# Sums over slots by identity matmuls into a PSUM bank, in a graph-attention kernel

**Profiler page.** The page is one execution under the profiler, slowest core; times in us unless marked ns, Lnnn a source line. Parts: engine busy times, 40 slices in busy tenths (PEclk is TensorE's granted clock), DMA queues, the critical chain, the costliest instruction groups (busy, mean ns, idle before and its releaser), DMA issues. The chain is left out here.

```text
span 2229.1 us, 16984 instructions
## 1 busy us (share of the span) xinstructions
PE 1092.5 (49%) x4914; PEld 492.6 (22%) x4914; DVE 1745.4 (78%) x3440; ACT 769.8 (35%) x1289; POOL 1184.2 (53%) x1167
## 2 busy tenths in 40 slices
PE   2886887787678899301600243342424241514230
PEld 1223343333453333100200021111101110202110
DVE  5999999998649999999383555868595859586868
ACT  4663854635245555200300133222313132313220
POOL 2000000000047777777776777777777777777760
PEclk9898888888669999755855576666767575757665
DMA  8301121021345222211220233252524342425252
GB/s 290 135 1 38 39 8 39 1 8 38 46 43 100 73 73 71 54 14 41 76 45 13 42 100 124 74 165 62 167 73 156 80 160 67 160 68 168 63 140 70
DMA packets 142649, 177.40 MB, mean 80 GB/s; under 512 B 64154, under 2 KB 115292, under 8 KB 132956
## 3 DMA queue, kind: packets, MB, share of 16 engines
q1 hardware_dynamic: 86988, 88.84, 13.9%
q0 software_dynamic: 40768, 42.44, 11.3%
q10 hardware_dynamic: 14800, 45.04, 5.2%
HBM read 99.82 MB, written 76.40 MB: 79 GB/s over the span
## 5 line engine op out<-in xcount | busy, mean ns | idle before, releaser
L534 POOL DMA_INDIRECT KC<-node_dram,KB x1026 | 1052.2, 1026 | 937.5 <-DMA node_dram<-node_out 625.1
L757 PE MATMUL hidden_out<-XT,W 128*128 128x512 f32 x512 | 290.6, 675 | 554.9 <-ACT ARENA_A L977 554.0
L762 PE MATMUL hidden_out<-ARENA_A,W 128*128 128x512 f32 x512 | 267.3, 648 | 24.9 <-ACT ARENA_A L977 24.9
L977 ACT ACTIVATE ARENA_A<-hidden_out,b1c 128x512 f32<-128x512 f32 x256 | 174.2, 687 | 245.3 <-PE hidden_out L757 244.7
L757 PEld LDWEIGHTS hidden_out<-XT,W 128*128 128x128 f32 x512 | 98.5, 213 | 703.7 <-ACT ARENA_A L977 583.2
L1695 DVE TENSOR_TENSOR KB<-KC,MB 128x320 f32<-128x320 f32 x66 | 29.2, 483 | 193.6 <-DMA KC<-payload,slot_idx 193.0
L1052 ACT ACTIVATE TA<-KB 128x320 f32<-128x320 f32 x64 | 26.0, 438 | 432.9 <-DVE KB L1705 432.8
L980 ACT ACTIVATE ARENA_A<-hidden_out,b2c 128x512 f32<-128x512 f32 x128 | 87.9, 687 | 188.3 <-PE hidden_out L762 188.3
L1867 DVE SCALAR_TENSOR_TENSOR XG<-XT,KB,XG 128x128 f32<-128x128 f32 x512 | 144.1, 346 | 3.7
L1711 DVE TENSOR_TENSOR KA<-KC,TA 128x1280 f32<-128x1280 f32 x66 | 95.2, 1483 | 56.9 <-ACT TA L1052 55.9
L762 PEld LDWEIGHTS hidden_out<-ARENA_A,W 128*128 128x128 f32 x512 | 98.4, 207 | 183.2 <-ACT ARENA_A L977 103.7
(11 more groups left out here) (407 smaller groups left out, 2140.3 us busy)
## 6 DMA issues: line engine op xcount, KB each, us to landing
ye_dram<-ARENA_D ACTq DMA_DIRECT2D x32, 1024.0 KB, 4.0
XT<-ye_dram SPq DMA_DIRECT2D x32, 1024.0 KB, 13.0
KC<-node_dram,KB POOLq DMA_INDIRECT x1026, 2.5
payload<-XT SPq DMA_DIRECT2D x1, 11520.0 KB
payload<-KC SPq DMA_DIRECT2D x115, 90.0 KB, 1.9
XG<-x_dram SPq DMA_DIRECT2D x32, 256.0 KB, 10.8
out_dram<-XG ACTq DMA_DIRECT2D x32, 256.0 KB, 2.9
KA<-in_L_ffn_edge_index_dram SPq DMA_DIRECT2D x1, 2048.0 KB, 9.0
```

Of the source, the lines that this page charges most:

```text
L534: pool.indirect_dma_start(row_buf[h][:, t, :], None, node_dram, bass.IndirectOffsetOnAxis(ap=KB[:, col:col + 1].bitcast(I32), axis=0)).the ...
L757: last = pe.matmul(PF[i % 2][:, :], W1[:, m // 2, (m % 2) * P:(m % 2) * P + P], XT[:, n * CHUNK:(n + 1) * CHUNK], start=True, stop=True)
L762: last = pe.matmul(PF[i % 2][:, :], W2[:, 2 * m + kk, :], HH[:, 2 * m + kk, :], start=kk == 0, stop=kk == 1)
L977: act.activation(HH[:, m, :], PF[i % 2][:, :], ACT.Gelu, bias=b1c[:, m:m + 1]).then_inc(S["hid_out"], 1)
```

**Starting point.**

| | before |
|---|---|
| time, median of 3 (lowest to highest) | 2232.26 us (2231.24 to 2236.48) |
| profiled execution: its own time / span | 2230.75 us / 2229.1 us |
| busy: TensorE, VectorE, ScalarE, GpSimd | 1092.5, 1745.4, 769.8, 1184.2 us |
| first and last slot group's scores start (L1695) | 1283.2, 2200.9 us |
| VectorE waits for slot gathers from 1260 us on | 193.0 us in 20 waits |
| granted TensorE clock, mean of the span | 0.733 |

**Task.**

```python
e = leaky_relu(a_src[src] + a_dst[dst], 0.2)            # 4 heads
e_max = segment_max(e, dst, num_segments=M)
ee = exp(e - e_max[dst])
denom = segment_sum(ee, dst, num_segments=M)
alpha = ee / (denom[dst] + 1e-16)
agg = segment_sum(h[src] * alpha[:, :, None], dst, num_segments=M)   # 4 heads x 4 experts
scores = layernorm(agg + b_gat).mean(heads)             # top 2 of 4 experts, softmax: the gates
out = sum(g[..., None] * expert_i(x))                   # 128 -> 256 gelu -> 128, four experts
```

**Patch.** The products over slots are no longer folded by VectorE in its own group. TensorE adds them, eight slots at a time, through an identity matmul into the bank `MB[1]` (5 matmuls of 512 columns); VectorE reduces the bank's eight partial sums later, after the scores of the next group, or at once for the last group of a set. `run_max` moves out of `MB[1]` into SBUF. `slots_used` is signalled after products and denominators. TensorE's program interleaves the sums with the halves of an expert chunk. `sums` keeps the folds, for the loop over extra lists.

```diff
+        run_max_in = sb("run_max_in", [P, P * HEADS])
-        a_dst, run_max = (k[:, :].rearrange("p (l g) -> p l g", g=HEADS) for k in MB)
+        SUMMED = CHUNK // (NODES * HE)
+        each_product = prod.rearrange("p i (w k) f -> p (i w) (k f)", k=SLOTS)
+        a_dst, run_max = (k[:, :].rearrange("p (l g) -> p l g", g=HEADS) for k in (MB[0], run_max_in))
+        slot_sums = MB[1][:, :].rearrange("p (c k) -> p c k", c=NODES)
...
+            def sum_slots(n):
+
+                pe.wait_ge(S["products_ready"], n + 1)
+                for k in range(0, SLOTS, SUMMED):
+                    last = pe.matmul(slot_sums, ident[:, :], each_product[:, :, k * HE:(k + SUMMED) * HE],
+                                     start=k == 0, stop=k + SUMMED == SLOTS)
+                last.then_inc(S["slots_summed"], 1)
...
-            for n in range(FIRST_CHUNKS, FFN_CHUNKS):
-                experts(n)
+            chunks = iter(range(FIRST_CHUNKS, FFN_CHUNKS))
+            experts(next(chunks))
+            for n in range(NODE_GROUPS):
+                chunk = next(chunks, None) if n % 2 == 0 else chunk
+                if chunk is not None:
+                    (hidden_layers, back_to_rows)[n % 2](chunk)
+                sum_slots(n)
...
+            def denominators(cols, then):
+
+                for i in range(SHARED):
+                    last = red(by_set(den_now)[:, i, :, :], exps[i].rearrange("p (w k) g -> p w g k", k=SLOTS),
+                               AX.X, ALU.add)
+                then(last)
+                return tt(by_node(denom[:, cols, :]), by_node(denom[:, cols, :]), by_set(den_now), ALU.add)
+
+            def summed_by_pe(n):
+
+                cols = slice(n * NODES, (n + 1) * NODES)
+                dve.wait_ge(S["slots_summed"], n + 1)
+                link(red(sum_now, slot_sums.rearrange("p c (k f) -> p c f k", f=HE), AX.X, ALU.add))
+                link(tt(by_node(agg[:, cols, :]), by_node(agg[:, cols, :]), by_set(sum_now), ALU.add))
...
                     scores(slot_rows[h], cols, link).then_inc(S["e_ready"], 1)
+                    if n > groups[0]:
+                        summed_by_pe(n - 1)
                     dve.wait_ge(S["e_exp"], n + 1)
-                    sums(slot_rows[h], cols, link).then_inc(slots_used[h], 1)
+                    products(slot_rows[h], cols, link, "products_ready")
+                    denominators(cols, link).then_inc(slots_used[h], 1)
                     dve.wait_ge(slots_used[h], n // 2 + 1)
+                summed_by_pe(groups[-1])
```

More of the change, by code:

```diff
@@ L332, in program @@
             degree_ready starts_turned catch_up_ready slot_idx_ready e_ready e_exp
-            score_var score_std logits_ready logits_exp init_done""".split()
+            score_var score_std logits_ready logits_exp init_done products_ready slots_summed""".split()
         S = {n: sem(n) for n in names}
@@ L750, in _, with hidden_layers @@
             last_chunk()
-            def experts(n):
+            def hidden_layers(n):
                 done = n * len(LAYERS)
@@ L764, in experts, with back_to_rows @@
                     last.then_inc(S["hid_ready"], 1)
-                pe.wait_ge(S["hid_out"], done + len(LAYERS) + 2)
+            def back_to_rows(n):
+                pe.wait_ge(S["hid_out"], n * len(LAYERS) + len(LAYERS) + 2)
                 for t in range(TPC):
@@ L770, in experts @@
                     last.then_inc(S["exp_ready"], 1)
+            def experts(n):
+                hidden_layers(n)
+                back_to_rows(n)
+            def sum_slots(n):
[4 more added lines that the diff above has]
+                last.then_inc(S["slots_summed"], 1)
             pe.wait_ge(S["yt_out"], NORMS)
@@ L1705, in scores, with products @@
                 return tt(every(terms), every(terms), bc(top_now, 2, [P, NODES, SLOTS, HEADS]), ALU.subtract)
-            def sums(rows, cols, then):
+            def products(rows, cols, then, ready=None):
                 parts = rows[:, :, :, HEADS:].rearrange("p w k (g x) -> p (w k) g x", g=HEADS)
@@ L1714, in sums @@
                 then(last)
+                if ready:
+                    dve.sem_inc(S[ready], 1)
                 then(tt(held, held, bc(kept, 3, [P, NODES, HEADS, EXPERTS]), ALU.mult))
                 then(tt(denom[:, cols, :], denom[:, cols, :], kept, ALU.mult))
-                each = prod.rearrange("p i (w k) f -> p (i w) (k f)", k=SLOTS)
+            def denominators(cols, then):
[9 more added lines that the diff above has]
+                link(tt(by_node(agg[:, cols, :]), by_node(agg[:, cols, :]), by_set(sum_now), ALU.add))
+            def sums(rows, cols, then):
+                products(rows, cols, then)
+                each = each_product
                 n = SLOTS
@@ L1722, in sums @@
                 then(red(sum_now, each[:, :, 0:n * HE].rearrange("p c (k f) -> p c f k", f=HE), AX.X, ALU.add))
[L1723 to L1727, removed]
+                then(denominators(cols, then))
                 return tt(by_node(agg[:, cols, :]), by_node(agg[:, cols, :]), by_set(sum_now), ALU.add)
```

**Predicted.** GpSimd's row gathers were taken to bound the stage up to the last gather, so nothing is gained earlier. Groups 30 and 31 lose 8.2 us: 2232.3 + 8.2 is 2240.5, say 2241 us, range 2233 to 2251 us.

**Outcome.** The edit saved 0.92% of the run time.

The kernel after the change takes 2211.51 us, median of 4 runs (2209.99 to 2216.79), beside 2232.53 us for the kernel before on the same chip: a ratio of 0.9908, 95% interval 0.9896 to 0.9920. That is 21 us less, where 8 us more was forecast.

The account below looks back on a forecast made before the run.

Parts of the forecast that it names:

- GpSimd's gathers bound the stage to its last group: From group 0 to the last gather, GpSimd, not VectorE, bounds; its 632 row gathers had only 0.3 us of issue gap each.
- VectorE work saved before that buys only longer waits: Before 2162.09 us, taking three folds (2.88 us) and one reduction (0.69 us) per group off VectorE only lengthens gather waits.
- the zero that the sum had for everything ahead of the last two groups: Before groups 30 and 31, the change was claimed to gain nothing.
- VectorE may wait some microseconds behind a hidden layer: Before the gathers end, TensorE's sums may make VectorE wait some us behind a hidden layer; gather waits absorb it.
- 4.1 us more each: Groups 30 and 31, each last of its set: from products' end to last sum, 9.6 us instead of 5.5 us.
- Ten matmul records: TensorE's five f32 matmuls per group, shown as ten records of 512 columns: 8.3 us cold, 4.7 us warm.
- the granted clock was 0.50: In groups 30 and 31 TensorE has no other work and the granted clock is 0.50; cold records assumed, 8.3 us.
- The reduction of 512 elements: VectorE's added reduction per group, estimated at 1.1 us by scale from 320 elements in 0.69 us.
- the last term: Groups 30 and 31 at the end, about 4.1 us lost in each: 8.2 us.
- a chance of 5% to a faster kernel: Whole kernel: faster by over 0.3% given 0.05, within 0.3% 0.32, slower by over 0.3% 0.63.
- its rivals: Last two groups: TensorE still warm, sums 4.7 us, only 0.5 us lost each, 2233 us; within 0.3% given 0.32.

**Why the prediction was wrong.**

**The main cause, missed.** The kernel became faster because the change took VectorE's folds, whose two inputs lie in SBUF, out of the way of GpSimd's gather issues, which set the pace: 24.3 us. The forecast said that GpSimd's gathers bound the stage to its last group, and that VectorE work saved before that buys only longer waits. The first half was right: in this stage GpSimd's row gathers never waited more than 0.3 us, before or after. The second half failed, and with it the zero that the sum had for everything ahead of the last two groups. It took the length of a gather issue as given, when VectorE's folds had a part in it. An issue that meets a VectorE instruction with both inputs in SBUF ends only some 0.8 us after that instruction does: it took 1.62 us under the first fold, and 0.95 us under a multiplication with one input in PSUM. After the change the same 672 issues took 852.2 us in place of 876.5 us, 24.3 us less, and that is the gain. With the folds put back beside TensorE's sums, the gathers took 877.0 us and the kernel 2235.9 us; with multiplications of the same lengths but one input in PSUM, 855.3 us and 2211.7 us; with the folds simply left out of the kernel before, 851.0 us and 2199.8 us. The profile of before held the hint: its row gathers had a mean of 1.026 us over the whole run and a median of 0.944 us, and the forecast read only the gaps between them.

The Trainium skill, "SBUF — State Buffer", section "Who interferes with whom", says that a VectorE instruction with two SBUF inputs contends with a GpSimd instruction that reads SBUF, and that one with at most one SBUF input, outside the 2-port modes, does not. By that rule the gathers, which take their row numbers from SBUF, would be held by the folds and not by the multiplications. The trace agrees: 1.62 against 0.95 us. That it is the read of the row numbers that waits is not shown by any run here.

**TensorE's sums within the stage.** The forecast said that VectorE may wait some microseconds behind a hidden layer and that the waits for gathers absorb it. That held: VectorE waited 122.2 us for the sums (11.3 us of them in the last two groups), at most 12.8 us at once, GpSimd was not delayed, and the folds it no longer runs had been 92 us of its time (2.88 us in 32 groups).

**The end.** The forecast gave the last two groups, which have no next group to hide behind, 4.1 us more each. The mechanism was right and the size too large: 2.9 and 2.7 us, 5.6 in place of 8.2 us. Ten matmul records took 7.21 and 7.02 us, not 8.3 us. TensorE had idled 12.06 and 34.12 us before them, and the granted clock was 0.50 (1.2 GHz) up to 2152 and 2193 us, as forecast, but 1.00 (2.4 GHz) from 2153 and 2194 us. The ten records of group 29, all at 1.00, took 4.56 us. The kernel before had shown such a rise: TensorE started at 1659.19 us after 42.62 us of idle time, at 0.50 up to 1663 us and at 1.00 from 1664 us, yet the forecast's sum gave all ten records the lower level. The reduction of 512 elements took 0.69 us, not 1.1 us. In the run with the folds back, where the gathers' gain is cancelled, this loss stands alone: 4.7 us over the kernel before.

**The sum.** 0.3 - 24.3 + 5.3 = -18.7 us in the profiled executions. The forecast had the last term, as 8.2, and no term for the middle one. It also gave only a chance of 5% to a faster kernel, because none of its rivals let VectorE's work change the pace of GpSimd.

**What to carry to other kernels.**

Where GpSimd's indirect gathers set the pace, look at the length of each issue and not only at the gaps: issues above their usual length point to VectorE instructions that read two SBUF operands at that moment. Moving such work to TensorE paid here even though VectorE had time to spare. Moving one operand to PSUM may pay too, but was not tried on the folds; multiplications of the folds' lengths with a PSUM operand left the kernel's time as it was and made the gathers 3.1 us longer. Sums that go to TensorE and come back cost a full round trip wherever no later work covers it: here VectorE stood still for 5.5 to 5.7 us in each of the last two groups, 2.7 to 2.9 us net of the folds.

**What the runs showed of the hardware.**

- In the kernel before, each of the 130 held gather issues ended 0.81 to 0.82 us after the VectorE instruction, whichever of the lines it was and however much of it was left. One that started 0.7 us into the first fold (1.49 us) thus took 1.6 us; the longest, 0.3 us into it, 1.99 us.
- The second fold (0.82 us) held no issue in the kernel before: in 30 groups an issue that the first fold had held ended 0.04 us before the end of the second (0.82 us after the first, as above), and the next one began under the third. So the excess depends on how issues and folds fall together, and not on fold time alone (24 us of excess from 92 us of folds).
- A reduction of 512 elements out of PSUM took 0.69 us, as long as one of 320 elements out of SBUF with the same stride of 16 elements (0.69 us, in the kernel before).
